# A second head of eight as a dense product: heads 3 and 7, their table streamed in pieces, one gathered head less

## The diff under test

Heads 3 and 7 are now dense (`DENSE = (3, 7)`, `ND = 2`), six heads are gathered. Each step runs two dense products, c = 2g (head 3) and 2g+1 (head 7), through the same `ps_z`, `ps_r` and `dense_w`. The table of the dense heads no longer lies in SBUF: SP streams it from HBM for every tile, one piece of 128 partitions x 2 KB for each product, into a ring of six `chunk` buffers, laid out in advance by the host as `dense_rows`. The space that this leaves, and half of the scratch that holds the descriptors of the dynamic DMAs (16384 to 8192 bytes), goes to a fifth row buffer. The orders of the engines are written anew: on PE the second product's values open the next step, the first product's spread stands ahead of `front` and `mix`, its values and the second spread behind `mix`; on ACT the second exponential stands behind `weigh`; on DVE weights and sums are placed around the pieces of `choose`. The codes (`chosen_keys`, now `dense_codes`) leave `choose` and run one a step in h=1 to 4 of the slot before the tile's own. The transposes move from the end of h=7 to the start of h=0.

The core of the diff:

```diff
-GSLOTS = 4
-DENSE = HEADS2 - 1
+GSLOTS = 5
+DENSE = (3, 7)
+CHUNKS = 6
...
-        dense_table = sb("dense_table", [P, NBLOCKS, KV])
+        chunk = [sb(f"chunk{k}", [P, PER_STEP, KV]) for k in range(CHUNKS)]
...
             @block.sync
+                def load_chunk(c):
+                    if c >= CHUNKS:
+                        sp.wait_ge(S["dense_ps"], c - CHUNKS + 1)
+                    sp.dma_start(chunk[c % CHUNKS][:, :, :], w2["dense_rows"][c % ND, c // ND % HEADS2]).then_inc(chunk_in[c % CHUNKS], 16)
+                for c in range(2 * ND):
+                    load_chunk(c)
+                for g in range(FIRST_STEP, ALL):
+                    slot, h = divmod(g, HEADS2)
+                    n = slot + TT
+                    if g >= 0:
+                        for c in range(ND * (g + 2), min(ND * (g + 3), ND * ALL)):
+                            load_chunk(c)
+                    if h == 7 and n < NTILES:
+                        if n >= TT + 2:
+                            store(n - TT - 2)
+                        if n + 2 < NTILES:
+                            sp.wait_ge(S["d_vals"], n + 1)
+                            load_kv(sp, n + 2)
+                        if n % TT == 0 and n + TT < NTILES:
+                            sp.wait_ge(S["mid_ready"], n + 1)
+                            load_q(sp, n // TT + 1)
...
             @block.tensor
+                    if 0 <= g - 1 < ALL:
+                        dense_values(ND * g - 1)
+                    if h == 0 and 0 <= slot < NTILES:
+                        dense_transposes(slot)
                     if h == 2 and 0 <= slot - 1 < NTILES:
                         keys(slot - 1)
                     if 0 <= w - 1 < ALL:
                         causal_transposes(w - 1)
                     if 0 <= w - 2 < ALL:
                         causal_values(w - 2)
+                    if 0 <= g < ALL:
+                        dense_spread(ND * g)
                     if 2 <= h <= 4 and 0 <= slot + 3 < NTILES:
                         front(slot + 3, h - 2)
                     if h == 6 and n < NTILES:
                         diagonal_dots(n)
+                    if 0 <= g - 1 < ALL and (g - 1) % HEADS2 not in DENSE:
+                        mix(g - 1)
                     if 0 <= g < ALL:
-                        dense_spread(g)
-                    if 0 <= g - 1 < ALL and (g - 1) % HEADS2 != DENSE:
-                        mix(g - 1)
+                        dense_values(ND * g)
+                        dense_spread(ND * g + 1)
                     if h == 7 and n < NTILES:
                         diagonal_values(n)
...
-                    if 0 <= g < ALL:
-                        dense_values(g)
-                    if h == 7 and 0 <= slot + 1 < NTILES:
-                        dense_transposes(slot + 1)
...
             @block.scalar
                     if 0 <= g < ALL:
-                        dense_exponentials(g)
+                        dense_exponentials(ND * g)
...
-                    if 0 <= g < ALL and h != DENSE:
+                    if 0 <= g < ALL and h not in DENSE:
                         weigh(g)
+                    if 0 <= g < ALL:
+                        dense_exponentials(ND * g + 1)
...
             @block.vector
+                def dense_codes(tile, part):
+                    i, second = divmod(part, 2)
+                    s.wait()
+                    s.did(dve.tensor_tensor(is_key, bc(number[:, :], 1, TOPK), bc(kept_at[:, i, second, :], 2, NKEYS), ALU.is_equal))
+                    s.wait()
+                    s.did(dve.tensor_tensor(is_key, is_key, bc(code_of_rank[:, :] if second else row_count[:, i, :], 2, NKEYS), ALU.mult))
+                    s.wait()
+                    s.did(dve.tensor_reduce(stack[tile % 2][:, i, 1, 1 - second, :], is_key.rearrange("p k c -> p c k"), AX.X, ALU.add))
+                    if part == 2 * ND - 1:
+                        s.wait()
+                        dve.sem_inc(S["stack_ready"], 1)
...
+                    if 0 <= g - 1 < ALL:
+                        dense_weights(ND * g - 1)
                     if d < ALL:
                         diagonal_unit(d)
+                    if 0 <= w < ALL:
+                        causal_max(w)
...
+                    if 0 <= g - 1 < ALL:
+                        dense_sum(ND * g - 1)
+                    if h == 0 and 0 <= slot < NTILES:
+                        s.wait()
+                        dense_split(slot)
                     if 0 <= chosen < NTILES:
                         choose(chosen, 2 * h)
-                    if 0 <= g - 1 < ALL:
-                        dense_sum(g - 1)
...
+                    if 0 <= g < ALL:
+                        dense_weights(ND * g)
+                    if 0 <= g - 1 < ALL and (g - 1) % HEADS2 not in DENSE:
                         store_mix(g - 1)
                     if 0 <= g < ALL:
-                        dense_weights(g)
+                        dense_sum(ND * g)
+                    if 0 <= chosen < NTILES and 2 * h + 1 < 13:
+                        choose(chosen, 2 * h + 1)
+                    if 1 <= h <= 2 * ND and 0 <= slot + 1 < NTILES:
+                        dense_codes(slot + 1, h - 1)
...
-    nc = bacc.Bacc("TRN2", target_bir_lowering=False, num_devices=1)
+    nc = bacc.Bacc("TRN2", target_bir_lowering=False, num_devices=1, dynamic_dma_scratch_size=8192)
```

More of the change, by code:

```diff
@@ L1511 @@
 KV = 2 * D
-GSLOTS = 4
-DENSE = HEADS2 - 1
+GSLOTS = 5
+DENSE = (3, 7)
+ND = len(DENSE)
+GATHERED = [h for h in range(HEADS2) if h not in DENSE]
+NG = len(GATHERED)
+CHUNKS = 6
 NBLOCKS = NKV // P
@@ L1559, in gather_unit @@
 def gather_unit(u):
-    return u // HEADS2 * DENSE + u % HEADS2
+    return u // HEADS2 * NG + sum(h < u % HEADS2 for h in GATHERED)
 def sequence_pipeline(nc, w1, w2, qkvT, h_in, h_out):
@@ L1668, in sequence_pipeline @@
         d_kv_in = [sem(f"d_kv_in{k}") for k in R]
+        chunk_in = [sem(f"chunk_in{k}") for k in range(CHUNKS)]
         dve_steps = sem("dve_steps")
@@ L1779, in _ @@
                     tile, h = divmod(u, HEADS2)
-                    if h == DENSE:
+                    if h in DENSE:
                         continue
@@ L2236, in dense_split @@
                 def dense_split(tile):
                     dve.wait_ge(S["stack_ps"], tile + 1)
-                    dve.wait_ge(S["z_ready"], HEADS2 * tile)
-                    s.did(dve.tensor_copy(stackT[:, 3, :], ps_r[:, P:2 * P]))
-                    s.did(dve.tensor_copy(stackT[:, 0, :], ps_r[:, 0:P]))
+                    dve.wait_ge(S["z_ready"], ND * HEADS2 * tile)
+                    both = ps_r[:, :].rearrange("p (n k t) -> p n k t", n=ND, k=2)
+                    s.did(dve.tensor_copy(stackT[:, :, 3, :], both[:, :, 1, :]))
@@ L2376 @@
         + ["L1_attn_" + n for n in "Wqkv_heads bqkv_heads W0_heads b0".split()]
-        + ["L1_ffn_" + n for n in "Wq_pkT keysT Wq table Wo".split()])
+        + ["L1_ffn_" + n for n in "Wq_pkT keysT Wq table dense_rows Wo".split()])
 def build(nc, a, out):
```

136 lines of the change are left out of this document (59 added, 77 removed).

## The program it belongs to

```python
q = x @ Wq_pk                          # per half p and head h: 32 numbers
sim = einsum('pnhd,pchd->pnhc', q, pk_keys)       # 2 halves x 8 heads x 64 keys
scores, idx = top_k(sim, 16)                      # 16 best of each half
score = scores[0][:, None] + scores[1][None, :]   # 256 pairs
final, at = top_k(score, 16)                      # 16 best pairs
rows = idx[0] + 64 * idx[1]  at  `at`,  + 4096 * h
w = softmax(final)
k[n, h] = sum_j w[j] * keys_table[rows[j]]        # 4096 rows a head, 64 wide
v[n, h] = sum_j w[j] * values_table[rows[j]]
out = causal_attention(x @ Wq / 8, k, v) @ Wo
```

## The kernel as it stood

| | |
|---|---|
| median of 3 runs | 6171.2 us (6161.56 to 6183.76) |
| profiled execution | 6186.85 us, its span 6185.1 us |
| busy share of the span | POOL 66%, PE 63%, DVE 54%, ACT 38% |
| mean granted TensorE clock | 0.724 of full speed |
| moved by the DMA engines | 315.92 MB, 239.31 MB of it by the gathers' queue |

### Its profile

How to read it: one execution, slowest core, us unless ns; L and a number is a source line. 1 busy time by engine, 2 the same in 40 slices (tenths; PEclk the granted TensorE clock), 3 DMA queues, 4 the chain that set the end, 5 groups by cost and what they waited for, 6 DMA issues and landing times.

```text
span 6185.1 us, 60232 instructions
## 1 busy us (share of the span) xinstructions
PE 3905.8 (63%) x16810; PEld 2352.6 (38%) x16810; DVE 3369.8 (54%) x11755; ACT 2373.5 (38%) x6190; POOL 4070.1 (66%) x3966
## 2 busy tenths in 40 slices
PE   3659997975556665566556565665656565666456
PEld 1227774432323333333333333333333333333334
DVE  5657774427755555555555555555555555555311
ACT  1236673322333434343434344343433333333322
POOL 6117882003577777777777777777777777777773
PEclk8557776655677777777777777777777777777776
DMA  1000001231122222222222222222222222222221
GB/s 31 12 13 24 24 19 34 80 104 40 53 55 55 55 63 56 55 55 63 55 55 56 67 56 56 63 56 56 56 63 55 56 55 55 56 52 52 52 53 28
DMA packets 214358, 315.92 MB, mean 51 GB/s; under 512 B 104191, under 2 KB 143684, under 8 KB 214032
## 3 DMA queue, kind: packets, MB, share of 16 engines
q0 software_dynamic: 118784, 239.31, 15.6%
q1 hardware_dynamic: 95248, 72.84, 3.8%
HBM read 279.39 MB, written 32.52 MB: 50 GB/s over the span
## 4 chain that ended last, share of the span: by engine, by line
POOL 56%; issue 17%; DVE 3%; PE 2%; ACT 0%; DMA 0%; POOLq 0%; DVEq 0%
POOL sq_rows L1794 56%; PE sq_ps_d L1818 1%; DVE sq_d_negmax L2103 0%; PE sq_ps_c L1841 0%; PE sq_ps_o L1860 0%; DVE sq_scratch L2196 0%; DVE sq_row_f L2198 0%; DVE sq_scratch L2194 0%; PE sq_ps_v L1884 0%; ACT sq_ps_d L1992 0%; DVE sq_sim_rest L2153 0%; DVE sq_top_at L2154 0%; PE sq_ps_t L1849 0%; DVE sq_stack L2219 0%; DVE sq_top_at L2165 0%
## 5 line engine op out<-in xcount | busy, mean ns | idle before, releaser
L1794 POOL DMA_INDIRECT sq_rows<-in_L_ffn_table,sq_row x3584 | 3501.1, 977 | 1224.8 <-issue 1091.7
L2059 ACT ACTIVATE sq_rows<-sq_rows,sq_weight 128x128 f32<-128x128 f32 x3584 | 1070.3, 388 | 2070.6 <-DMA sq_rows<-in_L_ffn_table,sq_row 2070.6
L1884 PE MATMUL sq_ps_v<-sq_rows,sq_ident 128*128 128x512 f32 x1792 | 1179.3, 818 | 831.8 <-ACT sq_rows L2059 831.8
L2317 DVE TENSOR_REDUCE sq_kv<-sq_ps_v 128x128 f32<-128x512 f32 x224 | 154.9, 692 | 1914.8 <-PE sq_ps_v L1884 1914.8
L1884 PEld LDWEIGHTS sq_ps_v<-sq_rows,sq_ident 128*128 128x128 f32 x1792 | 463.5, 273 | 1400.7 <-issue 1400.7
L1939 PE MATMUL sq_ps_z<-sq_stackT,sq_spread 128*128 128x128 bf16 x3072 | 357.2, 265 | 538.7 <-DVE sq_kv L2265 480.1
L1939 PEld LDWEIGHTS sq_ps_z<-sq_stackT,sq_spread 128*128 128x128 bf16 x3072 | 273.6, 121 | 629.9 <-DVE sq_kv L2265 519.7
L1818 PE MATMUL sq_ps_d<-sq_d_q,sq_d_k 64*128 64x512 f32 x512 | 351.8, 773 | 72.8 <-ACT sq_ps_d L1992 65.3
L999 POOL TENSOR_TENSOR at_psum_p<-at_prob 128x1024 f32<-128x1024 f32 x128 | 301.6, 2361 | 136.1 <-ACT at_prob L957 136.1
L859 DVE CUSTOM_DVE_ANT_1 at_att<-at_ps_att,at_bias 128x1024 f32<-128x1024 f32 x256 | 306.8, 1218 | 119.1 <-PE at_ps_att L1051 108.0
L1949 PE MATMUL sq_ps_z<-sq_dense_table,sq_dense_w 128*128 128x128 f32 x2048 | 319.1, 304 | 22.8 <-DVE sq_dense_w L2253 22.1
(11 more groups left out here) (366 smaller groups left out, 7153.2 us busy)
## 6 DMA issues: line engine op xcount, KB each, us to landing
sq_rows<-in_L_ffn_table,sq_row POOLq DMA_INDIRECT x3584
qkvT<-exp_rows SPq DMA_DIRECT2D x32, 768.0 KB, 3.3
sq_d_q<-qkvT SPq DMA_DIRECT2D x8, 1024.0 KB
sq_d_k<-qkvT SPq DMA_DIRECT2D x32, 256.0 KB
sq_d_v<-qkvT SPq DMA_DIRECT2D x32, 256.0 KB
at_parts_dram<-at_parts SPq DMA_DIRECT2D x8, 384.0 KB, 2.3
at_qS<-at_parts_dram SPq DMA_DIRECT2D x48, 64.0 KB, 2.3
at_kS<-at_parts_dram SPq DMA_DIRECT2D x48, 64.0 KB, 2.4
```

Source lines behind the costliest of these rows:

```text
L1794: pool.indirect_dma_start(rows[v % GSLOTS][:, k, :], None, w2["table"], bass.IndirectOffsetOnAxis(row[tile % 3][:, h, k:k + 1], 0)).then_i ...
L1884: mm = pe.matmul(ps_v[:, :], ident[:, :], slot[:, 4 * k:4 * k + 4, :].rearrange("p k c -> p (k c)"), start=(k == 0), stop=(k == TOPK // 4 ...
L2059: ins = act.activation(slot[:, k, :], slot[:, k, :], ACT.Copy, scale=weight[tile % 3][:, h, k:k + 1])
```

## Expected

POOL's gathers bound the kernel before; after, the other engines' chain would. 129 + 27 x 139 + 2 x 133 + 185 = 4333 against 4534.3, less 5 ahead, gave 5981, at the runs' median 5965 us; range 5650 to 6230.

## Measured

The kernel now needs 2.5% less time.

The changed kernel takes 6019.93 us, the median of four runs (6002.95 to 6029.12), against 6168.17 for the kernel before on the same chip (four runs, 6161.56 to 6183.76). The ratio is 0.9753 with a 95% interval from 0.9721 to 0.9785: 148 us faster. The forecast was 5965 us, in a range from 5650 to 6230.

A forecast was written before the change was run, and what follows sets the result against it.

The forecast's parts named there:

- The sum: First to last weighting: 129 + 27 x 139 + 2 x 133 + 185 = 4333 us, 201 less than before.
- Middle tiles: The 27 tiles between tile 0 and tile 28: 139 us each; each us a tile is 27 us.
- The walk: Steps h=0 to 7 priced between DVE's second weightings: 140.2 us a tile; with low starts, chance 0.58.
- the correction of 1.5 a tile: The same walk read 0.2 us long for a tile 0 step before the change, so 139 was taken.
- low starts: TensorE, idle where DVE is behind, begins most steps at 1.2 GHz: tile 140.2 us, against 128.7 at 2.4 GHz throughout.
- The slower rival: TensorE stays at 1.2 GHz through the mix in h=1, 2, 3, 7: 150 us a tile, about 6260; chance 0.12.
- The clock rule: TensorE loops whose matmuls wait every round start throttled: tile 140.2 us by that rule, 128.7 without it.
- Tiles 30 and 31: Selection gone, POOL the slower one again with about 8 units of 20.5 us left: 185 us for both.
- Pieces, ring, fifth buffer: Pieces hidden, taken as nothing; early rows cost nothing; halved ring making POOL wait: about 6370 us, chance 0.04.
- Prologue: Ahead of tile 0 DVE saves some 5 us: codes move into later steps, one head of table rows goes.
- h=5: Step of 19.4 us begun low: ACT's copy, behind the causal projection, ends at 13.35, weighing at 18.1.
- POOL still sets the pace: Rival: POOL's gathers bound the tile at 122.9 us, about 5530 us in all; chance 0.05.

The follow-up runs named there:

- E5: Changed kernel with 12 of 16 rows gathered in every unit from the sixth on (output not the reference's); 6019.2 us, ratio 0.9755.
- E12: Kernel before with 8 of 16 rows gathered in every unit from the fifth on (output not the reference's); 4946.37 us, ratio 0.8009.
- E7: Changed kernel with four row buffers instead of five; 6021.61 us, ratio 0.9772.
- E4: Kernel before with the descriptor ring halved from 16 KB to 8 KB and nothing else; 6172.99 us, ratio 1.0002.
- E3: Changed kernel with only the first six pieces loaded and read again by all later products (output not the reference's); 5981.41 us, ratio 0.9696.
- E9: Changed kernel with the causal output's transposes issued on TensorE ahead of the mix instead of behind the second spread; 5976.87 us, ratio 0.9696.
- E2: Changed kernel with the codes of h=1 to 4 ahead of the first weighting of their step instead of the second; 5539.42 us, ratio 0.8966.

## Review

### Why the prediction was right, and where its sizes were off

**The bound.** Right: the gathers taken away left another chain, and its length decides. E5 shows that POOL is off it, E12 that the same engines' chain was 107.3 before. Of the 656 us of gathers, 148 came out.

**The sum.** In the profiled execution the first to the last weighting takes 5932.4 - 1558.2 = 4374 us against the forecast's 4333 and 4534.3 before. Term by term (measured, forecast): tile 0, 125.7 and 129; tile 1, 133.2 and 139; the 26 tiles from 2 to 27, 140.67 and 139, 43 us in all; tiles 28 and 29, 256.8 and 266; tiles 30 and 31, 201.7 and 185. That is -3 - 6 + 43 - 9 + 17 = 42 us. With 23 less ahead of the first weighting than forecast and 4 more behind the last, the profiled execution's 6002.95 lies 22 above the 5981 of the sum. The other 33 of the median's 55 are the executions that the profiles show: 15.65 above the median before, 17 below it after. That the sum came so close is in part luck: its terms are 64 us too low here (43, 17 and 4) and 41 too high there (3, 6, 9 and 23), and most of the 23 has nothing to do with the change (see the prologue below).

**Middle tiles.** The walk's 140.2 was closer than the 139 that I took: the correction of 1.5 a tile, from a step at 2.4 GHz, did not carry over to steps with low starts. Single steps agree within 0.9 us but for h=2, 22.89 against 20.7. There I let the mix follow 5 us of work at about 4.0; it begins 1 us later than walked and takes 5.11 on average, because the low level often lasts through spread and front into it (the tile of 144.9 above). The slower rival, 1.2 GHz through the mix, thus was half true: it holds in most tiles in h=2 and in part in h=3 (4.74), not in h=1 and h=7 (3.67 and 3.65).

**The clock rule.** The Trainium skill, "TensorE: Matmul & The Clock Gate", section "HAM oscillation — how this bites in real kernels", has a loop whose matmuls wait in every round and so start every round throttled, which spoke for the low starts. The trace agrees: values behind 4.68 us of idle take 2.08 us, and the stretch is granted 0.79. Without low starts the walk gave a tile of 128.7; it is 140.7.

**Tiles 30 and 31.** The step that failed: POOL was to be the slower one again. E5 and E7 show the same 201.7 and 201.6 with fewer gathers and with four buffers, so it is the chain of the other engines, which was longer than the 8 units of 20.5 that the forecast left POOL to fetch; nobody waits for a gather there.

**Pieces, ring, fifth buffer.** Costed at nothing. E4 shows that for the ring, E7 for the buffer. For the pieces no wait shows; E3's 39 us stay unseparated from the clock.

**Prologue.** First weighting 28 us earlier, forecast 5. Of these, 22.7 lie in the layers ahead, which the change leaves as they are: the first gather starts at 1455.2 instead of 1477.9, and among the other profiled runs of this study it starts between 1456.4 and 1484.6. So about 5 are left, as forecast.

**h=5.** The walk came within 0.9 us (19.4 against 18.57) and named the late copy; that VectorE's own work ends only 1.35 us ahead of that weighting it did not say, and E9 ran into it.

**The rival "POOL still sets the pace"** gave 5530 "if codes and products overlap better than I walked". E2 made them overlap, and took 5539.
